# State products behind all value products, and the router in four column groups: one edit to a fused attention and mixture-of-experts kernel

## The chip, the cores and the metric

The kernel runs on one core of a Trainium2 chip. The metric is the device time of one execution in microseconds (us). A program on one core has five engines that work from their own instruction queues: TensorE (PE in the profile; PEld are its weight loads), VectorE (DVE), ScalarE (ACT), GpSimd (POOL) and SyncE (SP, which here issues DMAs only). Each queue is worked off in order; queues meet only at semaphores.

## The reference

Two sequences of 1024 tokens with 256 channels go through one block that is modulated by a vector `c`: layer norm, linear attention with decay (16 heads of 16 channels, in chunks of 128 tokens), a gated norm and a projection, a residual; then a second layer norm, a router, 16 experts of which each token takes 4, and a shared expert.

```python
def step(S, qkv):                       # one chunk of 128 tokens
    qi, ki, vi = qkv
    scores = jnp.einsum('bthd,bshd->bhts', qi, ki) * D[None]
    o_intra = jnp.einsum('bhts,bshd->bthd', scores, vi)
    o_inter = jnp.einsum('bthd,bhde->bthe', qi * decay_q[None, :, :, None], S)
    S_new = lam_C[None, :, None, None] * S + jnp.einsum('bshd,bshe->bhde', ki * decay_k[None, :, :, None], vi)
    return (S_new, o_intra + o_inter)
...
x = x + ga * attention(layernorm(x) * (1 + ca) + sa)
h = layernorm(x) * (1 + cb) + sb
router_logits = h @ gate_w.T            # 16 experts
topk_w, topk_idx = jax.lax.top_k(softmax(router_logits), 4)
shared = shared_expert(h) * sigmoid(h @ shared_gate_vec.T)
x = x + gb * (shared + sum over the 4 chosen experts of weight * expert(h))
```

## The kernel before

The 2048 tokens are 16 tiles of 128 (`NT = 16`), the tiles of the two sequences in turn. Everything is float32. A float32 product is several passes in the trace: each product of the code shows as two rows of MATMUL, a transpose as one.

**The attention loop.** All engines run `for s in range(NT + 8)` and call their parts with a lag: in step `s`, PE does the first transposes for tile `s`, the scores of tile `s - 2`, attention (`attend`) of tile `s - 3`, the output projection (`project_y`) of tile `s - 5`, the transposes of the second norm's rows (`transpose_h2`) of tile `s - 6` and the router (`router_logits`) of tile `s - 7`. What stands ahead of what on an engine is the order of the calls in that loop, written by hand. A tile below 0 or above 15 is skipped, so the steps from 16 on have ever less attention work, and halves of the shared expert's products (`hidden_fill`, `hidden_next`, line 1406) fill them.

**`attend(k)`** makes the output of tile `k` in `o_bank`. Line 1296 is 16 products of the values with the masked scores, each 32 columns wide and put at partitions 0, 32, 64 or 96 of the bank, so four of them stand in four column groups of the array. For `k >= 2` line 1293 adds two products over the full array with the state of the sequence; they stand between the first 8 and the last 8 of the others. Its end releases ACT, which copies `o_bank` to `oP` (line 519, `copy_o`). Behind it on PE come the router, `new_state` (line 1311), the first transposes of another tile (line 1214), and `output_rows` (line 1326), which needs `oP` and turns it back into rows in `y_bank`.

**`y_bank`** is shared by `output_rows`, `transpose_h2`, `transpose_o`, `project_y` and the router, one after the other, each waiting until the one before has been copied out.

**`router_logits(k)`** (line 1388) holds 128 columns of `h2T` (128 tokens) and streams the 32 columns of the router's weights, twice for the two halves of the channels. DVE copies 17 columns per tile (`copy_logits`, line 961), takes the top 8 (`top_experts`, 967), their indices (`expert_index`, 973), and one step later turns four indices into a one-hot table and a mask (`copy_choice` 979, `choice_onehot` 987, `choice_mask` 995).

**Behind the loop** PE counts the tokens of each expert out of the masks (`count_tokens`, lines 1462 to 1467). DVE makes slots of the counts, then 64 pairs of one-hot rows (lines 1072 and 1073), PE adds them up (1475), DVE makes `token_of` and `choice_of`, and with these GpSimd gathers the rows for 79 jobs of the experts. The jobs and the last sums take the rest of the time.

Of the kernel before, what the change touches and what calls it, by code (L numbers as in the profile page):

```python
# [23 lines left out]
P = 128  # L24
# [27 lines left out]
RW = 32  # L52
ROWS_HELD = 10
RESULTS = 4
CODE_BITS = 14

# [7 lines left out]
def build(nc, x, Wq, Wk, Wv, Wo, Wg1, Wg2, norm_w, c, wmod, router_w, expert_gu, expert_d, shared_gu, shared_d,  # L64
# [5 lines left out]
    with ExitStack() as ctx, ExitStack() as attention, ExitStack() as routing:  # L70
# [29 lines left out]
        choice = sb("choice", [P, NT, TOPK])  # L100
        onehot = sb("onehot", [P, NT, TOPK, E], BF16)
# [318 lines left out]
        def _(act):  # L420
# [212 lines left out]
            act.wait_ge(logits_done, NT)  # L633
# [153 lines left out]
        def _(dve):  # L787
# [168 lines left out]

            def copy_logits(k):
                if not live(k):
                    return
                dve.wait_ge(logits_ready, k + 1)  # L960
                dve.tensor_copy(logits[:, row_tile(k), :], y_bank[:, 0:E + 1]).then_inc(logits_done, 1)

            def top_experts(k):
                if not live(k):
                    return
                dve.wait_ge(logits_done, k + 1)
                dve.max(top8[:, row_tile(k), :], logits[:, row_tile(k), 0:E]).then_inc(top_done, 1)
# [7 lines left out]
            def copy_choice(k):  # L975
                if not live(k):
                    return
                dve.wait_ge(index_done, k + 1)
                dve.tensor_copy(choice[:, row_tile(k), :], top8_i[:, row_tile(k), 0:TOPK]).then_inc(choice_done, 1)

            def choice_onehot(k):
                if not live(k):
                    return
                dve.wait_ge(choice_done, k + 1)
                if k == 0:
                    dve.wait_ge(iota_done, 5)
                dve.tensor_tensor(onehot[:, row_tile(k), :, :], iota_f[:, 0:E].unsqueeze(1).to_broadcast([P, TOPK, E]),
                                  choice[:, row_tile(k), :].unsqueeze(2).to_broadcast([P, TOPK, E]), ALU.is_equal).then_inc(onehot_done, 1)

            def choice_mask(k):  # L990
                if not live(k):
                    return
                dve.wait_ge(onehot_done, k + 1)
                with nc.allow_low_precision(reason="counts up to 4 are exact in bfloat16"):
                    dve.tensor_reduce(mask[:, row_tile(k), :], onehot[:, row_tile(k), :, :].rearrange("p k e -> p e k"), AX.X, ALU.add).then_inc(masks_done, 1)
# [7 lines left out]

            for s in range(NT + 8):
# [3 lines left out]
                copy_choice(s - 8)  # L1008
                rotate_cos(s - 1)
                choice_onehot(s - 8)  # L1010
                choice_mask(s - 8)
# [22 lines left out]
                expert_index(s - 7)  # L1034
                decay_queries(s - 1)

            for b in range(B):
# [125 lines left out]
        def _(pe):  # L1163
# [110 lines left out]
            def attend(k):  # L1274
# [15 lines left out]
                for r in range(NR):  # L1290
                    if k >= B and r == 1:
                        for i in range(NR):
                            pe.matmul(o_bank[:, i * P:(i + 1) * P], state[b][:, i, :], qdT[b][:, i, :], start=(i == 1), stop=(i == 0))  # L1293
                    for j in range(PAIR):
                        for g in range(HG):
# [3 lines left out]
                                             stop=(j == PAIR - 1 and (r == 1 or k < B)))  # L1299
# [15 lines left out]
            def output_rows(k):  # L1315
# [3 lines left out]
                at_least(pe, logits_done, k - 3)  # L1319
# [9 lines left out]
            def transpose_o(k):  # L1329
# [4 lines left out]
                if not live(k - 2):  # L1334
                    at_least(pe, o_g_done, min(k + 2, NT))
                    at_least(pe, logits_done, k - 2)
# [7 lines left out]
            def project_y(k):  # L1344
# [6 lines left out]
                if not live(k):  # L1351
                    at_least(pe, h2T_done, k - 1)
                    at_least(pe, o_g_done, min(k + 2, NT))
                    at_least(pe, logits_done, k - 2)
# [5 lines left out]
            def transpose_h2(k):  # L1360
# [4 lines left out]
                if not live(k + 3):  # L1365
                    at_least(pe, logits_done, k)
# [7 lines left out]
            def router_logits(k):  # L1374
                if not live(k):
                    return
                pe.wait_ge(h2T_done, k + 1)
                if k == 0:
                    pe.wait_ge(w_r_in, 16)
                at_least(pe, x2_done, min(k + 3, NT))  # L1380
                if not live(k + 2):
                    at_least(pe, oT_done, min(k + 3, NT))
                    at_least(pe, h2T_done, k + 1)
                    at_least(pe, o_g_done, min(k + 4, NT))
                    at_least(pe, logits_done, k)
                t = row_tile(k)
# [269 lines left out]
```

## Time and profile before

| | |
|---|---|
| median of 3 runs | 515.35 us (515.07 to 517.74) |
| the profiled execution | 515.25 us |
| its span in the trace | 513.4 us |
| attention loop with all engines at work | about 60 to 158 us of the span |
| its last steps, with the shared expert as filling | 158 to 208.6 us |
| routing tables | 208.6 to 252 us |
| experts' jobs, then the last sums | 252 to 513 us |
| TensorE's share of the span | 490.1 us busy (95%) |
| VectorE's | 304.3 us busy (59%) |

The shares are means over stages with different limits. A row of the trace's timeline is a group of like instructions: start, time from the first's start to the last's end, engine, line, tile, shape, count, and in brackets how long the engine had stood idle before and what released it. Matmuls overlap: the end of one lies behind the start of the next, so what a group costs the engine is the time from its start to the start of the next group.

### The profile page before, as it was taken

The page shows a single profiled execution, that of the slowest core. Times are in us where ns is not written, and L with a number is a line of the kernel's source. Part 1 is how long each engine was busy: PE and PEld are TensorE (multiplying, and loading weights), DVE is VectorE, ACT ScalarE, POOL GpSimd, SP SyncE. Part 2 cuts the span into 40 slices and gives each one's busy share as a digit, 9 for nine tenths or more (in the row PEclk, how much of TensorE's full clock was granted, in tenths as well). Part 3 has the DMA queues.
Part 4 walks back from the last instruction along what each step waited for, and adds up shares of the span by engine and source line. Part 5 has one row for each costly group of instructions (what it writes and reads, how often), then busy time and mean ns, then how long its engine had stood idle before and what let it go on. Part 6 is the DMA issues. An engine that isn't in the chain of part 4 may idle for free.

```text
span 513.4 us, 9700 instructions
## 1 busy us (share of the span) xinstructions
PE 490.1 (95%) x2770; PEld 320.9 (62%) x2770; DVE 304.3 (59%) x866; ACT 208.2 (41%) x550; POOL 321.2 (63%) x326
## 2 busy tenths in 40 slices
PE   5889999999999889998899999999999999999996
PEld 3255666666666445655577777777777776655645
DVE  1479999899899544799522222222222222279996
ACT  2355565565564235223334334334334433324030
POOL 2337988788786465032677777777777777665140
PEclk9989999999999899999999999999999999999999
DMA  8949100000000001740233333333333333329901
GB/s 273 363 139 396 41 11 13 21 12 11 23 11 22 12 10 31 141 77 0 63 94 104 103 102 104 103 104 102 103 103 102 104 103 103 102 83 352 322 32 63
DMA packets 36507, 52.12 MB, mean 102 GB/s; under 512 B 6557, under 2 KB 29997, under 8 KB 36335
## 3 DMA queue, kind: packets, MB, share of 16 engines
q1 hardware_dynamic: 27759, 28.96, 18.4%
q0 software_dynamic: 7584, 20.72, 13.0%
q10 hardware_dynamic: 1120, 1.87, 1.1%
q8 instruction: 26, 0.43, 0.3%
q14 instruction: 18, 0.15, 0.1%
HBM read 36.98 MB, written 14.56 MB: 100 GB/s over the span
## 4 chain that ended last, share of the span: by engine, by line
PE 84%; DVE 10%; DMA 2%; issue 2%; POOL 1%; ACT 1%; SPq 0%; DVEq 0%; POOLq 0%; ACTq 0%
PE score_bank L1536 18%; PE score_bank L1406 11%; PE o_bank L1554 7%; PE y_bank L1554 6%; PE x_bank L1227 6%; PE v_bank L1241 5%; PE score_bank L1529 3%; DVE row_hot L1072 3%; PE o_bank L1296 3%; PE score_bank L1270 3%; PE y_bank L1357 3%; DVE blk_hot L1073 2%; PE x_bank L1547 2%; PE o_bank L1293 2%; PE v_bank L1547 2%
## 5 line engine op out<-in xcount | busy, mean ns | idle before, releaser
L1100 DVE TENSOR_TENSOR hid<-sg,score_bank 128x176 f32<-128x176 f32 x79 | 26.6, 337 | 145.6 <-ACT sg L620 145.6
L1536 PE MATMUL score_bank<-w_gu,xeT 128*128 x316 | 106.7, 460 | 0.0
L764 POOL DMA_INDIRECT xg<-h_rows,token_of x79 | 77.7, 983 | 31.8 <-issue 22.6
L769 POOL DMA_INDIRECT y_rows<-ys,choice_of x79 | 78.0, 988 | 29.7 <-issue 20.1
L1406 PE MATMUL score_bank<-h2T,ws_gu 128*128 128x512 f32 x160 | 73.1, 602 | 1.6 <-issue 1.6
L736 POOL TENSOR_TENSOR s_hid<-s_silu,s_up 128x512 f32<-128x512 f32 (+1 forms) x24 | 35.2, 1475 | 53.8 <-ACT s_up L567 20.1
L1536 PEld LDWEIGHTS score_bank<-w_gu,xeT 128*128 128x128 f32 x316 | 53.8, 190 | 16.7
L703 POOL TENSOR_TENSOR rms<-ss_eps,half_neg 128x16 f32<-128x16 f32 x16 | 46.5, 2909 | 19.3 <-DVE ss_eps L922 19.1
L1406 PEld LDWEIGHTS score_bank<-h2T,ws_gu 128*128 128x128 f32 x160 | 29.5, 191 | 32.8 <-issue 32.6
L620 ACT ACTIVATE sg<-score_bank 128x176 f32<-128x176 f32 x79 | 25.1, 317 | 56.1 <-PE score_bank L1536 56.1
L1554 PE MATMUL o_bank<-w_d,hidT 88*128 x160 | 41.2, 379 | 0.0
L1554 PE MATMUL y_bank<-w_d,hidT 88*128 x156 | 40.1, 379 | 0.0
L883 DVE TENSOR_TENSOR probs_all<-score_bank,decay_t 128x512 f32<-128x512 f32 x64 | 39.6, 679 | 0.0
L1227 PE MATMUL x_bank<-w_qk,hT 128*128 128x512 f32 x64 | 33.4, 649 | 0.6 <-ACT hT L466 0.6
L1529 PE MATMUL score_bank<-ident,xg 128*128 128x128 f32 x158 | 30.8, 275 | 2.3 <-DMA xg<-h_rows,token_of 2.3
L685 POOL TENSOR_TENSOR rope_b<-qk,rope_t 128x256 f32<-128x256 f32 x16 | 17.7, 1108 | 22.6 <-ACT qk L475 22.6
L616 ACT COPY xeT<-score_bank 128x256 f32<-128x256 f32 x79 | 29.7, 376 | 2.9 <-PE score_bank L1529 2.3
L1241 PE MATMUL v_bank<-w_vg,hT 128*128 128x512 f32 x64 | 30.2, 594 | 0.0
L1529 PEld LDWEIGHTS score_bank<-ident,xg 128*128 128x128 f32 x158 | 21.4, 141 | 12.2 <-DMA xg<-h_rows,token_of 4.0
L1554 PEld LDWEIGHTS o_bank<-w_d,hidT 88*128 88x128 f32 x160 | 27.2, 190 | 2.3
L624 ACT COPY ys<-y_bank 128x256 f32<-128x256 f32 x39 | 14.5, 372 | 33.3 <-PE y_bank L1554 33.3
L1554 PEld LDWEIGHTS y_bank<-w_d,hidT 88*128 88x128 f32 x156 | 26.5, 190 | 2.1
(193 smaller groups left out, 896.9 us busy)
## 6 DMA issues: line engine op xcount, KB each, us to landing
w_gu<-y_rows SPq DMA_DIRECT2D x16, 512.0 KB, 6.5
w_gu<-in_expert_gu SPq DMA_DIRECT2D x1, 5632.0 KB
w_d<-in_expert_d SPq DMA_DIRECT2D x1, 2816.0 KB
h_rows<-h SPq DMA_DIRECT2D x16, 128.0 KB, 1.7
out_rows<-result SPq DMA_DIRECT2D x16, 128.0 KB, 1.7
x_all<-in_x SPq DMA_DIRECT2D x2, 640.0 KB, 8.5
ws_gu<-in_shared_gu SPq DMA_DIRECT2D x2, 640.0 KB, 8.0
xg<-h_rows,token_of POOLq DMA_INDIRECT x79, 2.8
```

Of the source, the lines that this page charges most:

```text
L616: act.copy(xeT[u % 2][:, :, :], bank[u % 2][:, 0:D].rearrange("p (k t) -> p k t", k=KC)).then_inc(xeT_done, 1)
L703: pool.tensor_tensor(rms[k % B][:, :], ss_eps[k % B][:, :], half_neg[:, :], ALU.pow).then_inc(rms_done, 1)
L736: pool.tensor_tensor(s_hid[:, m, 0:n], s_silu[m % 2][:, 0:n], s_up[m % 2][:, 0:n], ALU.mult).then_inc(s_hid_done, 1)
L764: pool.indirect_dma_start(xg[s % 4][:, :], None, h2_rows, bass.IndirectOffsetOnAxis(ap=token_of[:, s:s + 1], axis=0)).then_inc(gathered[s ...
L769: pool.indirect_dma_start(y_rows, bass.IndirectOffsetOnAxis(ap=choice_of[:, s:s + 1], axis=0), ys[s % 4][:, :], None).then_inc(y_stored[s ...
L883: dve.tensor_tensor(probs[k % B][:, g], score_bank[g][:, :, :], decay_t[:, g, :, :], ALU.mult).then_inc(probs_done, 1)
L1227: last = pe.matmul(x_bank[:, :], hT[k % B][:, c, :], w_qk[:, c, :], start=(c == 0), stop=(c == KC - 1))
L1241: last = pe.matmul(v_bank[:, :], hT[k % B][:, c, :], w_vg[:, c, :], start=(c == 0), stop=(c == KC - 1))
L1406: last = pe.matmul(bank[2 * (m % 2) + g], ws_gu[:, k, g, m * P:(m + 1) * P], h2T[:, k, q * 512:(q + 1) * 512], start=(k == 0), stop=(k == ...
L1529: last = pe.transpose(bank[u % 2][:, k * P:(k + 1) * P], xg[u][:, k * P:(k + 1) * P], ident[:, :])
L1536: last = pe.matmul(bank[2 + (u + 1) % 2][:, 0:2 * I_E], xeT[(u + 1) % 2][:, k, :], w_gu_flat[:, bass.ds(e * (KC * 2 * I_E) + k * 2 * I_E, ...
L1554: last = pe.matmul(bank[6 + (u + 1) % 2][:, 0:D], hidT[(u + 1) % 2][:, h, :], w_d_flat[:, bass.ds(e * (2 * D) + h * D, D)], start=(h == 0) ...
```

## The change

Two parts of PE's program change, and with the second the routing on DVE.

1. In `attend`, the two state products stand behind all 16 value products.
2. The router works on four tiles at a time, in steps 10, 14, 18 and 22. `router_products` holds 32 columns of weights per column group and streams 128 tokens of another tile through each group: 8 products. DVE copies the 128x128 result (`copy_products`). One step later PE transposes it once (`router_rows`) and DVE copies the rows of four tiles at once (`copy_logits`). For the last group both happen in step 22, with half of the shared expert's products between them. On DVE, `top_experts` and `expert_index` run per tile four steps later than before, and choice, one-hot and mask once per four tiles. For the last four tiles all of it stands behind the loop.

`output_rows` gets a wait on `x2_done` that the router's wait had covered before. The counts of `logits_done` become `routed(k)`.

```diff
@@ attend
                 for r in range(NR):
-                    if k >= B and r == 1:
-                        for i in range(NR):
-                            pe.matmul(o_bank[:, i * P:(i + 1) * P], state[b][:, i, :], qdT[b][:, i, :], start=(i == 1), stop=(i == 0))
                     for j in range(PAIR):
                         for g in range(HG):
                             last = pe.matmul(o_bank[PAD * g:PAD * (g + 1), r * P:(r + 1) * P],
...
-                                             stop=(j == PAIR - 1 and (r == 1 or k < B)))
+                                             stop=(j == PAIR - 1 and k < B))
+                if k >= B:
+                    for r in range(NR):
+                        last = pe.matmul(o_bank[:, r * P:(r + 1) * P], state[b][:, r, :], qdT[b][:, r, :], start=False, stop=(r == NR - 1))
@@ output_rows
                 pe.wait_ge(o_copied, k + 1)
-                at_least(pe, logits_done, k - 3)
+                at_least(pe, logits_done, routed(k - 3))
+                at_least(pe, x2_done, k - 1)
@@ router_logits
+                if live(k) and k % GROUP == GROUP - 1:
+                    router_products(k)
+                if live(k) and k % GROUP == 0 and k > 0:
+                    router_rows(k)
...
-                t = row_tile(k)
                 for c in range(KC):
-                    last = pe.matmul(y_bank[:, 0:RW], h2T[:, c, t * P:(t + 1) * P], w_r[:, c, :], start=(c == 0), stop=(c == KC - 1))
+                    for j in range(GROUP):
+                        t = row_tile(k + 1 - GROUP + j)
+                        last = pe.matmul(y_bank[RW * j:RW * (j + 1), 0:P], w_r[:, c, :], h2T[:, c, t * P:(t + 1) * P], start=(c == 0), stop=(c == KC - 1))
                 last.then_inc(logits_ready, 1)
+            def router_rows(k):
...
+                pe.wait_ge(logits_done, routed(k))
+                pe.transpose(y_bank[:, 0:P], logitsT[:, :], ident[:, :]).then_inc(logits_ready, 1)
@@ PE's loop
                 router_logits(s - 7)
                 hidden_next(s - 7, 0, [1])
+                last_rows(s - 7)
                 hidden_next(s - 7, 1, [0])
@@ DVE's functions
+            def copy_products(k):
+                if live(k) and k % GROUP == GROUP - 1:
+                    dve.wait_ge(logits_ready, routed(k + 1))
+                    dve.tensor_copy(logitsT[:, :], y_bank[:, 0:P]).then_inc(logits_done, 1)
...
+                dve.wait_ge(logits_ready, 2 * g + 2)
+                dve.tensor_copy(group_rows(logits[:, :, :], g),
+                                y_bank[:, 0:P].rearrange("p (j b e) -> p b j e", b=B, e=RW)[:, :, :, 0:E + 1]).then_inc(logits_done, 1)
...
+            def early(step, k):
+
+                if live(k, GROUP):
+                    step(k - GROUP)
@@ DVE's loop
-                copy_choice(s - 8)
+                early(copy_choice, s - 8)
...
-                copy_logits(s - 7)
+                copy_rows(s - 7)
...
-                top_experts(s - 7)
+                early(top_experts, s - 7)
...
-                expert_index(s - 7)
+                early(expert_index, s - 7)
...
+            copy_logits(NT)
+            for k in range(NT - GROUP, NT):
+                top_experts(k)
+            for k in range(NT - GROUP, NT):
+                expert_index(k)
+            copy_choice(LAST)
+            choice_onehot(LAST)
+            choice_mask(LAST)
```

On PE, in step 7, the first with a router (rows: line, operation, output and inputs, shape, count of products). Before:

```order
L1357 MATMUL y_bank<-w_og,oT 128x256 x2
L1296 MATMUL o_bank<-probs_all,v 32x128 x8
L1293 MATMUL o_bank<-qdT,state 128x128 x2
L1296 MATMUL o_bank<-probs_all,v 32x128 x8
L1388 MATMUL y_bank<-w_r,h2T 128x32 x2
L1311 MATMUL v_bank<-v,k_dec 128x128 x2
L1214 MATMUL x_bank<-ident,xn 128x128 x2
L1326 MATMUL y_bank<-ident,oP 128x128 x2
```

The same stretch of PE in the changed kernel, in step 10, which has the router's products of tiles 0 to 3:

```order
L1403 MATMUL y_bank<-w_og,oT 128x256 x2
L1338 MATMUL o_bank<-probs_all,v 32x128 x16
L1344 MATMUL o_bank<-qdT,state 128x128 x2
L1439 MATMUL y_bank<-h2T,w_r 32x128 x8
L1356 MATMUL v_bank<-v,k_dec 128x128 x2
L1259 MATMUL x_bank<-ident,xn 128x128 x2
L1372 MATMUL y_bank<-ident,oP 128x128 x2
```

In step 11 one transpose (line 1450) stands where line 1439 stands here, and in steps 7 to 9 and 12, 13 nothing does: the state products are followed by line 1356.

On PE at the end of the loop, from step 20's shared products to the first product of the count. Before:

```order
L1406 MATMUL score_bank<-h2T,ws_gu 128x512 x4
L1388 MATMUL y_bank<-w_r,h2T 128x32 x2
L1371 MATMUL y_bank<-ident,h 128x128 x2
L1397 MATMUL score_bank<-h2T,ws_gu_tail 128x512 x2
L1388 MATMUL y_bank<-w_r,h2T 128x32 x2
L1371 MATMUL y_bank<-ident,h 128x128 x2
L1406 MATMUL score_bank<-h2T,ws_gu 128x512 x2
L1388 MATMUL y_bank<-w_r,h2T 128x32 x2
L1406 MATMUL score_bank<-h2T,ws_gu 128x512 x4
L1462 MATMUL v_bank<-mask,before 128x256
```

The same stretch in the changed kernel:

```order
L1471 MATMUL score_bank<-h2T,ws_gu 128x512 x4
L1417 MATMUL y_bank<-ident,h 128x128 x2
L1462 MATMUL score_bank<-h2T,ws_gu_tail 128x512 x2
L1417 MATMUL y_bank<-ident,h 128x128 x2
L1471 MATMUL score_bank<-h2T,ws_gu 128x512 x2
L1439 MATMUL y_bank<-h2T,w_r 32x128 x8
L1471 MATMUL score_bank<-h2T,ws_gu 128x512 x2
L1450 MATMUL y_bank<-ident,logitsT 128x128
L1471 MATMUL score_bank<-h2T,ws_gu 128x512 x2
L1528 MATMUL v_bank<-mask,before 128x256
```

Two router products are gone, the third is the group's, and a transpose stands between the last two halves of the shared products.

On DVE at the end of the loop. Before, for the last tile:

```order
L961 COPY logits<-y_bank 128x17
L967 MAX top<-logits 128x8
L973 MAX_INDEX top_i<-top,logits 128x8
L979 CAST choice<-top_i 128x4
L987 TENSOR_TENSOR onehot<-iota_f,choice 128x64
L995 TENSOR_REDUCE mask<-onehot 128x16
```

In the changed kernel, from the copy of the last products on:

```order
L972 COPY logitsT<-y_bank 128x128
L989 MAX top<-logits 128x8
L995 MAX_INDEX top_i<-top,logits 128x8
L1002 CAST choice<-top_i 128x2x8
L1013 TENSOR_TENSOR onehot<-iota_f,choice 128x128 x2
L1026 TENSOR_REDUCE mask<-onehot 128x32 x2
L977 COPY logits<-y_bank 128x2x34
L989 MAX top<-logits 128x8 x4
L995 MAX_INDEX top_i<-top,logits 128x8 x4
L1002 CAST choice<-top_i 128x2x8
L1013 TENSOR_TENSOR onehot<-iota_f,choice 128x128 x2
L1026 TENSOR_REDUCE mask<-onehot 128x32 x2
```

The six kinds of instruction behind the last router product have become two rounds: one for the third group of tiles, then one for the last four.

## Rows read from the trace of the kernel before

**Rows 1.** The page, part 4: engines' shares of the chain that ended last.

```profile
PE 84%; DVE 10%; DMA 2%; issue 2%; POOL 1%; ACT 1%; SPq 0%; DVEq 0%; POOLq 0%; ACTq 0%
```

**Rows 2.** Three windows: length; busy time (instructions) of PE, PEld, DVE, ACT, POOL; granted clock; DMA.

```profile
107.30:117.00 9.70, 9.70 (x85) 6.33 (x84) 8.96 (x27) 5.68 (x16) 7.82 (x9) 1.00 0.04 15
...
171.57:176.01 4.44, 4.44 (x8) 2.10 (x8) 0.71 (x4) 1.08 (x2) 0.93 (x2) 0.62 0.00 0
...
210.12:252.09 41.97, 38.07 (x195) 24.55 (x194) 39.08 (x154) 10.88 (x22) 11.53 (x10) 1.00 0.31 56
```

**Rows 3.** Timeline of step 7, from `attend` to `output_rows`: PE, and ACT's copy.

```profile
68.43 0.64 PE L1296 MATMUL o_bank<-probs_all,v 128*32 128x128 f32 x16
69.01 0.71 PE L1293 MATMUL o_bank<-qdT,state 128*128 128x128 f32 x4
69.65 0.64 PE L1296 MATMUL o_bank<-probs_all,v 128*32 128x128 f32 x16
70.22 0.63 PE L1388 MATMUL y_bank<-w_r,h2T 128*128 128x32 f32 x4
70.69 0.69 PE L1311 MATMUL v_bank<-v,k_dec 128*128 128x128 f32 x4
71.22 0.38 PE L1214 MATMUL x_bank<-ident,xn 128*128 128x128 f32 x2
71.44 0.38 PE L1326 MATMUL y_bank<-ident,oP 128*128 128x128 f32 x2
...
70.36 0.37 ACT L519 COPY oP<-o_bank 128x256 f32<-128x256 f32 x1 [1.54 <-PE o_bank L1296]
```

**Rows 4.** Timeline of PE: `attend` of tile 1, without state; four passes between others.

```profile
41.84 1.08 PE L1296 MATMUL o_bank<-probs_all,v 128*32 128x128 f32 x32
42.85 0.71 PE L1311 MATMUL v_bank<-v,k_dec 128*128 128x128 f32 x4
43.40 0.27 PE L1214 MATMUL x_bank<-ident,xn 128*128 128x128 f32 x1
...
73.10 0.60 PE L1256 MATMUL o_bank<-ident,rot 128*128 128x128 f32 x4
```

**Rows 5.** Timeline of step 17: PE's `attend` and `output_rows`, DVE's copy of the logits.

```profile
163.98 0.65 PE L1296 MATMUL o_bank<-probs_all,v 128*32 128x128 f32 x16
...
167.11 0.30 PE L1326 MATMUL y_bank<-ident,oP 128*128 128x128 f32 x1 [0.41 <-DVE logits L961]
...
166.79 0.17 DVE L961 COPY logits<-y_bank 128x17 f32<-128x17 f32 x1
```

**Rows 6.** Timeline of step 15: PE's start of `attend`, and DVE around it.

```profile
146.16 0.64 PE L1296 MATMUL o_bank<-probs_all,v 128*32 128x128 f32 x16
...
145.43 0.75 DVE L987 TENSOR_TENSOR onehot<-iota_f,choice 128x64 bf16<-128x64 f32 x1
...
146.41 0.42 DVE L939 TENSOR_TENSOR x_all<-y_bank,x_all 128x256 f32<-128x256 f32 x1
...
148.22 0.14 DVE L955 TENSOR_SCALAR minus_mean<-mv 128x1 f32<-128x1 f32 x1
```

**Rows 7.** Timeline of steps 20 to 22: PE, then DVE behind the last router product.

```profile
198.76 0.53 PE L1388 MATMUL y_bank<-w_r,h2T 128*128 128x32 f32 x4
199.71 0.41 PE L1371 MATMUL y_bank<-ident,h 128*128 128x128 f32 x2 [0.42 <-issue]
...
204.68 0.53 PE L1388 MATMUL y_bank<-w_r,h2T 128*128 128x32 f32 x4
205.04 3.68 PE L1406 MATMUL score_bank<-h2T,ws_gu 128*128 128x512 f32 x8
208.56 0.27 PE L1462 MATMUL v_bank<-mask,before 128*128 128x256 bf16 x1
...
205.24 0.17 DVE L961 COPY logits<-y_bank 128x17 f32<-128x17 f32 x1 [0.32 <-PE y_bank L1388]
...
206.40 0.26 DVE L995 TENSOR_REDUCE mask<-onehot 128x16 bf16<-128x64 bf16 x1
```

More of the change, by code:

```diff
@@ L54, with routed @@
 RESULTS = 4
+GROUP = P // RW
+GROUPS = NT // GROUP
 CODE_BITS = 14
+def routed(tiles):
+    return tiles // GROUP + (tiles - 1) // GROUP if tiles > 0 else 0
 def at_least(eng, semaphore, value):
@@ L100, in build @@
         choice = sb("choice", [P, NT, TOPK])
+        logitsT = sb("logitsT", [P, P])
         onehot = sb("onehot", [P, NT, TOPK, E], BF16)
@@ L975, in copy_choice @@
             def copy_choice(k):
-                if not live(k):
+                if not (live(k) and k % GROUP == GROUP - 1):
                     return
+                g = k // GROUP
                 dve.wait_ge(index_done, k + 1)
-                dve.tensor_copy(choice[:, row_tile(k), :], top8_i[:, row_tile(k), 0:TOPK]).then_inc(choice_done, 1)
+                dve.tensor_copy(group_rows(choice[:, :, :], g), group_rows(top8_i[:, :, :], g)[:, :, :, 0:TOPK]).then_inc(choice_done, 1)
             def choice_onehot(k):
-                if not live(k):
+                if not (live(k) and k % GROUP == GROUP - 1):
@@ L990, in choice_mask @@
             def choice_mask(k):
-                if not live(k):
+                if not (live(k) and k % GROUP == GROUP - 1):
                     return
-                dve.wait_ge(onehot_done, k + 1)
-                with nc.allow_low_precision(reason="counts up to 4 are exact in bfloat16"):
-                    dve.tensor_reduce(mask[:, row_tile(k), :], onehot[:, row_tile(k), :, :].rearrange("p k e -> p e k"), AX.X, ALU.add).then_inc(masks_done, 1)
+                g = k // GROUP
+                for b in range(B):
+                    t = b * NCH + GROUP // B * g
+                    dve.wait_ge(onehot_done, B * g + b + 1)
+                    with nc.allow_low_precision(reason="counts up to 4 are exact in bfloat16"):
+                        dve.tensor_reduce(mask[:, t:t + GROUP // B, :], onehot[:, t:t + GROUP // B, :, :].rearrange("p j k e -> p j e k"),
+                                          AX.X, ALU.add).then_inc(masks_done, 1)
@@ L1007, in _ @@
                 statistics(s - 5, 2, [6, 7])
[L1008 removed]
+                early(copy_choice, s - 8)
                 rotate_cos(s - 1)
[L1010 to L1011 removed]
+                early(choice_onehot, s - 8)
+                early(choice_mask, s - 8)
                 statistics(s - 2, 1, [1, 2])
@@ L1374, in router_logits, with router_products @@
             def router_logits(k):
-                if not live(k):
-                    return
+                if live(k) and k % GROUP == GROUP - 1:
+                    router_products(k)
+                if live(k) and k % GROUP == 0 and k > 0:
+                    router_rows(k)
+            def router_products(k):
                 pe.wait_ge(h2T_done, k + 1)
-                if k == 0:
+                if k == GROUP - 1:
                     pe.wait_ge(w_r_in, 16)
```

48 lines of the change are left out of this document (32 added, 16 removed).

## The prediction, made before the changed kernel ran

> **What bounds the kernel now.** I read the page's chain first: 84% of it is PE, 10% DVE [rows 1]. So in most places a microsecond off PE counts, and in some only one off DVE does. Windows cut at the starts of `attend` say which. A step of the full attention loop takes 9.70 us, in all of which PE is busy; DVE is busy for 8.96 of them, GpSimd for 7.82 [rows 2]. PE sets this stage, and what it saves counts until another engine's result comes too late. From the count of the tokens to the first job, DVE has 39.08 busy of 41.97 us and makes everything in a row [rows 2]: there the moment at which the count starts is what matters. The jobs behind it aren't touched and shift as a whole.
>
> The timeline then gives the steps' inner spacing. Since passes overlap, I count from start to start. In step 7 [rows 3]: 8 value products 0.58, state products 0.64, 8 value products 0.57, router 0.47, `new_state` 0.53, first transposes 0.22, together 3.01 us from `attend` to `output_rows`.
>
> **Part 1, the state products.** All 16 value products in one piece take 1.01 (32 passes), not 0.58 + 0.57 [rows 4]. Four passes over the full array that follow column groups take 0.55 [rows 4]; in the middle, with column groups behind them too, 0.64 [rows 3]. Four full passes that follow full ones have 0.11 each, 0.44 together (0.60 less the last pass's 0.27, by three) [rows 4]. So each change between column groups and the full array costs 0.1 to 0.2 us, and one there and one back go. New, without a router: 1.01 + 0.55 + 0.44 + 0.22 = 2.22. Old without a router: 3.01 - 0.47 + 0.02 = 2.56.
>
> **The wait that is next.** `output_rows` needs `oP`. `attend` would end at 1.01 + 0.71 = 1.72 [rows 4]. ACT starts 0.07 behind the end (70.29, 70.36) and takes 0.37 [rows 3], so `oP` stands at 2.16. PE resumes 0.15 behind what it waits for (166.96, 167.11) [rows 5]: 2.31. So I take 2.31 where 2.22 would be possible; between no wait and twice this one the gain per step moves by 0.09. Everything behind `output_rows` is tied to it as before, on PE as on the others.
>
> **Part 2, the router.** Per step, against the old 3.01 or 2.56:
> - Steps 5 and 6 had no router: 2.56 to 2.31, 0.25 each, 0.50.
> - Steps 7, 8, 9, 12, 13 lose it: 3.01 to 2.31, 0.70 each, 3.50.
> - Steps 10 and 14 have the group's products. Their shape, 128 rows, 32 columns, 128 streamed, is that of 8 value products: 0.57 [rows 3]. They stand between full products, so both changes come back: 1.01 + 0.64 + 0.57 + 0.55 + 0.22 = 2.99. Gain 0.04 together. Bounds for the products: 0.50, half of what 32 such passes take [rows 4], and 1.76, if their 16 passes don't overlap (0.11 each).
> - Step 11 has one transpose, 0.11, and `output_rows` waits until DVE has copied the four tiles' rows. DVE comes to that behind `minus_mean`, which ends 2.20 behind the start of `attend` (148.36, 146.16) [rows 6]; with no one-hot ahead of the residual some 0.1 earlier. With a copy of 0.23 (between 0.17 for 17 values and 0.37 for 256 on ACT) and 0.15 to resume: 2.48. Gain 0.53.
> - Step 15 has the same, and on DVE the first group's two one-hots and two masks, twice as wide, ahead of the residual. The old single one-hot took 0.75 there [rows 6]; a second and the second mask make the copy about 0.9 later: 3.45, a loss of 0.44. Between 0.3 (they fit in) and 1.6 more.
> - Step 16 has no first transposes: 2.79 to 2.31, 0.48.
> - Step 17: 163.98 to 167.11 is 3.13, with waits on the residual and on the copy of the logits [rows 5]. Both belong to the router's use of `y_bank`. New 2.31, gain 0.82; DVE's masking of scores behind it ends this stretch, and it hangs on `output_rows`.
> - Steps 18 and 19: group products for a router, then a transpose and its copy for a router and its copy. Nothing.
> - Step 20: `transpose_h2` waited for the router and its copy out of `y_bank`, 198.76 to 199.71 [rows 7]. Both go: 0.95. The next one waits on ScalarE and GpSimd work that begins behind the copy of this one, so it moves along, and step 21's router is under that wait and brings nothing more.
> Sum 0.50 + 3.50 + 0.04 + 0.53 - 0.44 + 0.48 + 0.82 + 0.95 = 6.38 us.
>
> **What it costs behind the loop.** Let R be the last router product's start, 204.68. Before, its masks are done at 206.66, and PE counts at 208.56, R + 3.88, only because 8 passes of the shared expert are ahead [rows 7]: the single tile's selection was hidden. In the changed kernel the group's products take 0.66 (0.57 and the change of shape), four shared passes 1.76 (3.52 for 8) [rows 7], so the transpose starts at R + 2.42 and is there at 2.76. By then DVE has its first round (copy of the products, one tile's top and index, choice, two one-hots, two masks) to finish, 8 instructions of the 0.24 worked out below, 1.9 us from R + 0.9 on, so the second begins at R + 2.9. One tile's chain of six kinds takes 1.42 (205.24 to 206.66) [rows 7], 0.24 for each. The second round has 8 instructions more, none waiting for the one ahead: between 0.11 and 0.24 each, I take 0.17, 1.36. Masks at R + 2.9 + 1.42 + 1.36 = 5.68, count at 5.83. PE has its last shared passes done at R + 4.3 and stands for 1.5 us. Loss 1.95, bounds 1.5 and 2.9 (wider instructions included). I put 2.2, for the count's own products may run slower behind a wait. Nothing hides it: the chain behind the count is DVE's. PE's shared passes behind it are cover for DVE before and after.
>
> DVE sheds 12 copies of logits, and most of its choices, one-hots and masks, in the loop; it isn't the bound there, so that is nothing in itself. `mean` waits and stores of h2 are untouched. No DMA is moved.
>
> **Sum.** 515.25 (the profiled execution; span 513.4 and 1.85 around it) - 6.38 + 2.2 = 511.07. The median of the runs is 0.1 above that execution: 511.2 us, 0.8% faster.
>
> **Rivals.**
> - *VectorE sets the pace.* It is idle for only 0.74 of 9.70 us [rows 2], and a step is to become 9.0. For it: a one-hot that took 0.75 under GpSimd's work [rows 6]. Against: it sheds a copy, a choice, a one-hot and a mask per step, and from `output_rows` on nothing changes. If only 0.4 of the 0.70 can be had in seven steps (7 to 9, 11 to 13, 16), that is 2.1 less, 513.3. The Trainium skill, "TensorEngine Tiling (Array Packing)", section "PSUM Bottleneck", says that once tiling speeds up TensorE the copies out of PSUM may become the bound; no run here shows it yet.
> - *The clock.* After PE's wait at 170 us, 171.57 to 176.01 had a granted clock of 0.62, between the two levels, 1.2 and 2.4 GHz [rows 2]: at the full one it would be 4.44 x 0.62 = 2.75 us, 1.7 less. The new wait ahead of the count may do the same to the count's products and what follows: up to 1.7 more, 512.9. If instead the old fall goes away: 509.5. The Trainium skill, "TensorE: Matmul & The Clock Gate", Part 1, says that idling brings the array back to the lower clock; the trace agrees for the one wait named, with 0.62.
> - *The groups don't overlap*, and the change doesn't do what it says: 16 passes of 0.11 are 1.76, not 0.57, four times 1.2 more: 516.0. Against it stand the value products of the same shape [rows 3].
> - *Slower: the selection of the last four tiles.* 14 instructions on DVE in a row with PE waiting. If each were held up by GpSimd as the one-hot of step 15, 0.75, they'd take 10.5, the count would come at R + 13.5, a loss of 9.7, and the time 518.6. It decides from a loss of 6.4, 0.52 per instruction; the chain in that place had 0.24, with GpSimd idle.
>
> **Chances.** Forecast 0.64, VectorE 0.13, clock 0.12, no overlap 0.05, slow selection 0.06. A measurement of this kernel tells 0.5%, 2.6 us, from no change. The forecast's own range, 509.5 to 512.7 (waits at `oP` 0.7 either way, step 15 by 1, selection by 0.7), is faster; VectorE and clock are split at 512.8: faster 0.69, same 0.25, slower 0.06. For 8 in 10 the range takes in these two: 509.2 to 513.6.
>
> **What the profile after would show.** Steps of the loop of 9.0 instead of 9.70 us in five of nine, 9.7 in steps 10 and 14, more in 15. 32 passes of line 1338 in about 1.01. A small wait of PE on `oP` (line 527's copy) in each step. Line 1439's 16 passes in 0.57. The first count product 5.8 behind the last group's first router product, and PE idle ahead of it. It would be wrong if PE shows waits elsewhere in the steps, on DVE above all, if line 1439 takes over a microsecond, or if the count comes more than 7 us behind.

## The result, and the profile after

| | before | changed |
|---|---|---|
| median, 4 runs each | 515.86 us (515.07 to 517.74) | 508.82 us (507.56 to 510.50) |
| ratio | | 0.987, 95% interval 0.983 to 0.990 |
| profiled execution | 515.25 | 509.9 |
| its span | 513.4 | 508.1 |

The change gains 7.0 us, 1.4%, more than the 4.2 forecast, and the time lies 0.4 us under the range. The page of the changed kernel begins so (busy time and share of the span; granted clock in 40 slices; the chain that ended last):

```profile
span 508.1 us, 9664 instructions
...
PE 480.8 (95%) x2774; PEld 314.2 (62%) x2774; DVE 294.2 (58%) x830; ACT 208.7 (41%) x550; POOL 322.6 (63%) x326
...
PEclk9989999999999999999999999999999999999999
...
PE 74%; DVE 11%; issue 5%; POOL 4%; DMA 3%; SPq 2%; ACT 1%; DVEq 0%; POOLq 0%
```

The share of PE says nothing: 95% before and after. Windows cut at the starts of `attend` show what was gained where. Columns as in [rows 2]; the lines are steps 7, 10, 11, 15, 16 and 17, then the stretch to the last group's products, from there to the count, and from the count to the first job:

```profile
67.94:76.89 8.95, 8.95 (x82) 5.85 (x81) 8.07 (x23) 5.70 (x16) 8.17 (x8) 1.00 0.05 17
94.80:104.50 9.70, 9.70 (x97) 6.32 (x96) 8.04 (x20) 5.70 (x16) 7.85 (x9) 1.00 0.04 15
104.50:113.69 9.19, 9.19 (x82) 5.97 (x81) 8.36 (x23) 5.82 (x16) 7.85 (x9) 1.00 0.05 17
141.30:151.40 10.10, 9.46 (x82) 6.00 (x81) 9.31 (x27) 5.72 (x15) 7.66 (x9) 1.00 0.05 15
151.40:158.95 7.55, 7.42 (x76) 4.95 (x75) 7.16 (x21) 3.94 (x11) 6.59 (x7) 1.00 0.05 17
158.95:168.38 9.43, 6.76 (x68) 4.10 (x67) 5.64 (x17) 2.55 (x7) 4.74 (x5) 1.00 0.05 17
168.38:195.83 27.45, 25.26 (x121) 12.72 (x120) 8.79 (x39) 11.72 (x27) 18.12 (x21) 1.00 0.07 21
195.83:201.13 5.30, 4.38 (x26) 1.88 (x26) 4.34 (x29) 1.91 (x4) 0.00 (x0) 1.00 0.72 144
201.13:243.53 42.40, 39.23 (x224) 25.92 (x225) 39.32 (x156) 10.53 (x21) 10.55 (x9) 1.00 0.29 53
```

Steps 7 to 9, 12 and 13 take 8.95 instead of 9.72 [rows 2 has 9.70 for one of them], with PE busy throughout. The group's step is as long as before, step 15 is longer, and in it PE is busy for only 9.46 of 10.10 us. Step 17 answers to the stretch from 163.98 to 176.01 of before: 12.03 us, with the lowered clock [rows 2] in it; here it is 9.43 at full clock.

The timeline of PE and ACT in step 8 answers to [rows 3]:

```profile
76.89 1.08 PE L1338 MATMUL o_bank<-probs_all,v 128*32 128x128 f32 x32
77.90 0.71 PE L1344 MATMUL o_bank<-qdT,state 128*128 128x128 f32 x4
78.45 0.61 PE L1356 MATMUL v_bank<-v,k_dec 128*128 128x128 f32 x4
78.89 0.38 PE L1259 MATMUL x_bank<-ident,xn 128*128 128x128 f32 x2
79.11 0.40 PE L1372 MATMUL y_bank<-ident,oP 128*128 128x128 f32 x2
...
78.65 0.37 ACT L527 COPY oP<-o_bank 128x256 f32<-128x256 f32 x1 [1.37 <-PE o_bank L1344]
```

From start to start 1.01, 0.55, 0.44, 0.22: to the hundredth the 2.22 that the prediction worked out without a wait on `oP`. The wait on `oP` isn't there: the copy ends at 79.02, and `output_rows` starts at 79.11, where it would have been anyhow.

Behind the loop, timeline of PE and then of DVE; it answers to [rows 7]:

```profile
195.83 0.65 PE L1439 MATMUL y_bank<-h2T,w_r 128*32 128x128 f32 x16
196.40 1.98 PE L1471 MATMUL score_bank<-h2T,ws_gu 128*128 128x512 f32 x4
198.22 0.27 PE L1450 MATMUL y_bank<-ident,logitsT 128*128 128x128 f32 x1
198.33 1.88 PE L1471 MATMUL score_bank<-h2T,ws_gu 128*128 128x512 f32 x4
201.13 0.28 PE L1528 MATMUL v_bank<-mask,before 128*128 128x256 bf16 x1 [0.92 <-DVE mask L1026]
...
197.85 0.64 DVE L1026 TENSOR_REDUCE mask<-onehot 128x32 bf16<-128x128 bf16 x2
198.53 0.23 DVE L977 COPY logits<-y_bank 128x68 f32<-128x68 f32 x1
198.79 0.41 DVE L989 MAX8 top<-logits 128x8 f32<-128x16 f32 x4
...
200.44 0.64 DVE L1026 TENSOR_REDUCE mask<-onehot 128x32 bf16<-128x128 bf16 x2
```

The 16 passes in column groups take 0.57, as the value products did. DVE's second round goes from 198.53 to 201.08, and PE waits 0.92 for its end. The count comes 5.30 behind the products; before it was 3.88.

**Where the time went.** Lead of the changed kernel's profile over that of before, from the starts in both timelines:

| place | lead, us | gained since the line above |
|---|---|---|
| `attend` of tile 0, untouched work | 0.47 | 0.47 |
| of tile 4, behind steps 5 and 6 | 0.49 | 0.02 |
| of tile 12, behind steps 7 to 14 | 4.86 | 4.37 |
| of tile 13, behind step 15 | 4.47 | -0.39 |
| of tile 14, behind step 16 | 5.03 | 0.56 |
| of tile 15, behind step 17 | 7.63 | 2.60 |
| last router products | 8.85 | 1.22 |
| count | 7.43 | -1.42 |
| first job's rows | 7.37 | -0.06 |
| end of the span | 5.3 | -2.1 |

The last line isn't due to the order of work: PE stood still for the third gather of rows. PE in the changed kernel's profile, idle time and releaser in brackets:

```profile
244.72 0.44 PE L1595 MATMUL score_bank<-ident,xg 128*128 128x128 f32 x2 [0.78 <-DMA xg<-h_rows,token_of]
244.99 1.35 PE L1602 MATMUL score_bank<-w_gu,xeT 128*128 x4
248.15 0.44 PE L1595 MATMUL score_bank<-ident,xg 128*128 128x128 f32 x2 [1.80 <-DMA xg<-h_rows,token_of]
```

Before and in the repetition below the 1.80 is missing. Two of the three other executions, at about the same mean clock, took 507.56 and 507.74, some 2.2 us less than the profiled one, which fits.

### The profile page after: what moved, and what is told of

Its sections match the earlier page's. It is cut to its first block, busy times and chain, and to the rows that moved or that the text cites. A ratio compares the mean times of both kernels' runs of the same rounds, so it can differ in the third digit from the quotient of the medians.

```text
span 508.1 us, 9664 instructions
## 1 busy us (share of the span) xinstructions
PE 480.8 (95%) x2774; PEld 314.2 (62%) x2774; DVE 294.2 (58%) x830; ACT 208.7 (41%) x550; POOL 322.6 (63%) x326
## 4 chain that ended last, share of the span: by engine, by line
PE 74%; DVE 11%; issue 5%; POOL 4%; DMA 3%; SPq 2%; ACT 1%; DVEq 0%; POOLq 0%
PE score_bank L1602 17%; PE score_bank L1471 11%; PE o_bank L1620 6%; PE y_bank L1620 6%; PE x_bank L1272 4%; DVE row_hot L1117 4%; PE v_bank L1286 3%; PE score_bank L1595 3%; PE score_bank L1315 2%; PE y_bank L1403 2%; PE o_bank L1338 2%; DVE blk_hot L1118 2%; DMA xg<-h_rows,token_of 2%; PE x_bank L1613 2%; PE v_bank L1613 2%
## 5 line engine op out<-in xcount | busy, mean ns | idle before, releaser
L1471 PEld LDWEIGHTS score_bank<-h2T,ws_gu 128*128 128x128 f32 x160 | 29.3, 190 | 33.1 <-issue 32.9
L632 ACT COPY ys<-o_bank 128x256 f32<-128x256 f32 x40 | 14.9, 373 | 31.7 <-PE o_bank L1620 31.7
```

What stands on the lines that cost most here:

```text
L1471: last = pe.matmul(bank[2 * (m % 2) + g], ws_gu[:, k, g, m * P:(m + 1) * P], h2T[:, k, q * 512:(q + 1) * 512], start=(k == 0), stop=(k == ...
```

## The experiments

My theory after the result: the order of work gives about 5.5 us, and the clock that didn't fall at 170 us the rest. Rivals: the gain is all of one part; it comes of the state products' later place and not of the change of array shape; the fall at 170 us has nothing to do with PE's wait there. The ratios are against executions of the kernel before: 22 for e1 to e4 (median 515.87), 19 for e5 to e8 (515.66), 11 for e9 and e10 (516.80).

| run | median | ratio (95%) | what |
|---|---|---|---|
| e1 | 515.13 | 0.999 (0.996 to 1.001) | the kernel before |
| e2 | 510.10 | 0.989 (0.985 to 0.993) | state products only |
| e3 | 512.83 | 0.994 (0.991 to 0.997) | router only |
| e4 | 510.06 | 0.987 (0.984 to 0.991) | the changed kernel |
| e5 | 513.51 | 0.995 (0.992 to 0.997) | changed, state products split |
| e6 | 509.20 | 0.986 (0.982 to 0.990) | changed, masks over two steps |
| e7 | 507.30 | 0.983 (0.980 to 0.987) | changed, last selection early |
| e8 | 512.23 | 0.993 (0.990 to 0.995) | before, shared half in the wait |
| e9 | 508.57 | 0.984 (0.978 to 0.988) | changed, shared half in the wait |
| e10 | 505.69 | 0.979 (0.975 to 0.983) | changed, with the edits of e6, e7 and e9 |

**The kernel before and the changed one again.** No edit.

> The kernel before, unchanged, for the spread of its time and of its mean granted clock. If the fall of TensorE's clock behind the wait at about 170 us belongs to the old order of work, every execution has a mean clock of about 0.993, as the one with the profile had, and the profile shows again a stretch of about 4.4 us below the full clock in step 18. If it comes by chance, part of the executions has 0.997 and is 1.5 to 2 us faster than the others. If the gain of the changed kernel was all in the order of work and none in the clock, executions of one clock differ from those of the other by less than 0.5 us.

> The changed kernel, unchanged, for its spread. Two things vary in what was seen so far: the mean granted clock (0.992 in one of four executions) and how soon the first gathers of rows land ahead of the experts' jobs (2 us in the profiled execution). By chance in both kernels: the clock is 0.992 or 0.997 in part of the executions here too, in about the same share as in the kernel before. By order of work: nearly all executions at 0.997.

Of the 64 executions of the kernel before in these experiments, 4 had a mean clock of 0.999 or 1.0 and took 512.2 to 513.6 us; the 60 others had 0.993 or less: 38 at 0.991 to 0.993 took 514.3 to 516.8, and 22 below that 516.8 to 520. Of 10 of the changed kernel, 6 had 0.995 to 0.997 and took 507.6 to 509.9, and 4 had 0.990 to 0.992 and took 510.5 to 511.3. So an execution with a lower mean clock takes longer in either kernel, and the lower means are rarer in the changed one, but not gone. The windows of step 17, `attend` of tile 14 to that of tile 15, show it: before again, then changed again (clock in the third column from the end).

```profile
163.37:175.42 12.05, 9.18 (x71) 5.16 (x71) 7.54 (x24) 2.54 (x7) 4.84 (x5) 0.86 0.04 14
```

```profile
159.29:170.16 10.87, 8.20 (x68) 4.70 (x67) 5.61 (x17) 2.55 (x7) 4.70 (x5) 0.84 0.04 14
```

The same code of the changed kernel took 9.43 in its first profile and 10.87 here: 1.44 us of clock. With a fall in both, the order of work gains 12.05 - 10.87 = 1.18 in this step, not 2.60. All other steps agree to 0.03 between the two profiles.

Every fall of the clock in the twelve profiles has the same size. In windows of 1 us, what each of the 21 falls takes from the full clock adds up to 1.70 or 1.71 us; from the rows it is 4.44 x 0.38 = 1.69 [rows 2] or 10.87 x 0.16 = 1.74. That is 0.0033 of a whole execution, so the mean clock counts the falls: about 1.0 is none, 0.997 one, 0.993 two, 0.990 three. By this count nearly all executions of the kernel before had two falls or more, and 6 of 10 of the changed kernel had one.

**The state products alone.** The edit of `attend` in the diff ahead of the prediction, without the rest.

> Only the state products moved behind the value products, the router per tile as before. If changes between column groups and the full array are what is saved, each step from 7 to 15 takes 9.37 instead of 9.72 us (1.01 + 0.55 + 0.44 + 0.44 + 0.22 = 2.66 from the start of attend to output_rows instead of 3.01), and the kernel is about 4 us faster than before. If VectorE sets the pace of the loop, the steps stay above 9.6 us, TensorE waits on VectorE in them, and the gain is below 1.5 us.

Steps 7 and 9 take 9.38, step 8 9.52, steps 10 to 15 9.38 to 9.42 against 9.72: the saving is 0.2 to 0.34 in each, and the forecast shape of the step holds. Its profile had the full clock throughout, and step 17 took 10.26. Time 5.8 us below the kernel before; at equal clock 508.9 to 509.1 against 512.2 and 512.5 at a mean of 1.0, 3.4 us. Step 6 is a miss that both profiles of the changed kernel share: 9.56 instead of 9.27 before. In it `transpose_h2` waits 0.56 on DVE's `o_g`. There VectorE does set the pace, as the rival said, in one step; in step 8 `output_rows` starts 0.11 later than in step 7.

**The router alone.** All of the diff but `attend`.

> Only the router changed, the state products in the middle as before. Steps 7 to 9, 12 and 13 are to take 9.25 instead of 9.72 us, step 15 about 0.4 us more than before, the wait ahead of transpose_h2 in step 20 to be gone (1.0 to 1.2 us), and 1.4 us lost ahead of the count: about 2.5 to 3 us faster than before. If the whole gain of the changed kernel came from the state products, this one is no faster than before or slower by the 1.4 us of the tail.

Steps 7 to 9, 12, 13 take 9.27, steps 10 and 14 9.71 and 9.70, step 15 10.10, the count comes 5.31 behind the products. Ratio 0.994: 3.0 us. Both parts are worth having. In the steps without a router they add: 9.72 less 0.34 less 0.45 is 8.93, measured 8.95. In the whole they don't: from `attend` of tile 0 to the count, e3 is 3.2 us shorter than the kernel before and e2 4.8, of which about 1.4 is clock; 3.2 and 3.4 are more than the 5.5 of both. The group's step shows one place where they don't. Windows of e3, step 9 and step 10:

```profile
89.14:98.41 9.27, 9.27 (x82) 5.89 (x81) 8.00 (x19) 5.70 (x16) 7.84 (x9) 1.00 0.05 17
98.41:108.12 9.71, 9.71 (x98) 6.34 (x97) 8.04 (x20) 5.70 (x16) 7.85 (x9) 1.00 0.05 15
```

Here the group's products come right behind value products in column groups and cost 0.44. In the changed kernel they stand between full products and cost 0.75 (9.70 less 8.95): there the group pays the return that the state products have saved. No run has the group's products between value products and state products.

**The state products split.**

```diff
                 for r in range(NR):
+                    if k >= B and r == 1:
+                        pe.matmul(o_bank[:, 0:P], state[b][:, 0, :], qdT[b][:, 0, :], start=False, stop=False)
...
                 if k >= B:
-                    for r in range(NR):
-                        last = pe.matmul(o_bank[:, r * P:(r + 1) * P], ...
+                    last = pe.matmul(o_bank[:, P:2 * P], state[b][:, 1, :], qdT[b][:, 1, :], start=False, stop=True)
```

> The changed kernel with one state product in the middle of the value products and one behind them: the same products, but one more return between column groups and the full array. If each such return costs 0.33 us, the steps of 8.95 us become 9.25 to 9.3 (those without a router on TensorE), 13 tiles have it, and the kernel is about 4 us slower than the changed one: about 513 to 514 us. If what the state products gained was their later place (their operands ready, a wait gone), half of it stays: steps of 9.1, and 2 us slower.

Windows of step 8 and step 10:

```profile
79.44:88.73 9.29, 9.29 (x81) 5.87 (x81) 7.92 (x19) 5.71 (x16) 8.26 (x10) 1.00 0.04 14
98.02:108.06 10.04, 10.04 (x98) 6.34 (x97) 8.04 (x20) 5.71 (x16) 7.86 (x9) 1.00 0.04 15
```

Steps 7 to 9, 12, 13 take 9.28 or 9.29 instead of 8.95, the group's 10.04 instead of 9.70. With as many products and half of them at the old place, all of the 0.33 is back, not half. So it is the return between column groups and the full array that costs, not how many full products stand there. What in the engine makes it cost that, no run shows. Time 3.5 to 4.7 us above the two medians of the changed kernel; 4 had been expected.

**One-hots and masks over two steps.** On VectorE, sequence 0's in step 15 as before, sequence 1's one step later, behind the next rotation:

```diff
-                early(choice_onehot, s - 8)
-                early(choice_mask, s - 8)
+                early(choice_onehot, s - 8, [0])
+                early(choice_mask, s - 8, [0])
+                early(choice_onehot, s - 9, [1])
+                early(choice_mask, s - 9, [1])
```

> The changed kernel with the one-hots and masks of a group split over two steps of VectorE, as much per step as the kernel before had. If step 15 takes 10.1 us because VectorE comes to the copy of the logits too late behind two one-hots and two masks, it takes 9.2 to 9.4 here, as step 11 does (9.19), and step 16 no more than 0.1 more: 0.7 us faster than the changed kernel. If the rows' transpose or its wait on TensorE is what costs, step 15 stays near 10.

Step 15 takes 9.25, step 16 7.57 (7.55). The timeline of DVE in step 15, first of the changed kernel, then of this one:

```profile
140.58 1.55 DVE L1013 TENSOR_TENSOR onehot<-iota_f,choice 128x128 bf16<-128x128 f32 x2
142.06 0.64 DVE L1026 TENSOR_REDUCE mask<-onehot 128x32 bf16<-128x128 bf16 x2
142.63 0.40 DVE L947 TENSOR_TENSOR x_all<-y_bank,x_all 128x256 f32<-128x256 f32 x1
```

```profile
140.36 0.82 DVE L1013 TENSOR_TENSOR onehot<-iota_f,choice 128x128 bf16<-128x128 f32 x1
141.21 0.39 DVE L1026 TENSOR_REDUCE mask<-onehot 128x32 bf16<-128x128 bf16 x1
141.51 0.42 DVE L947 TENSOR_TENSOR x_all<-y_bank,x_all 128x256 f32<-128x256 f32 x1
```

Relative to the start of `attend` (141.30 and 141.08) the residual starts at 1.33 and 0.43: 0.90, of which 0.85 reaches the step. Behind the loop 0.14 is lost again: the count comes 5.44 behind the last group's products, not 5.30. The median of 4 executions can't show the difference of 0.7: two of them had a mean clock of 0.993.

**The last selection early.** The third group's five kinds of instruction go ahead of the last copy of products on DVE, and `router_rows(NT)` between the two products of a shared half on PE:

```diff
-                hidden_next(s - 7, 0, [1])
-                last_rows(s - 7)
+                hidden_next(s - 7, 0, [1], lambda: router_rows(NT))
...
+                if s == LAST + 7:
+                    top_experts(LAST - GROUP)
+                    expert_index(LAST - GROUP)
+                    copy_choice(LAST - GROUP)
+                    choice_onehot(LAST - GROUP)
+                    choice_mask(LAST - GROUP)
                 copy_rows(s - 7)
```

> The changed kernel with the third group's selection ahead of the last copy of products on VectorE, and the last transpose between the two products of the next shared half. The count then starts 4.3 to 4.6 us behind the last group's products instead of 5.3. If VectorE's chain behind the count is what follows, the first job comes 0.7 to 1.0 us earlier too; if TensorE's shared products set it, nothing is gained.

The count comes 4.45 behind the products, 0.85 sooner, and the whole of it reaches the rest of the chain: `choice_of` starts 37.81 us behind the count in the changed kernel's profile (201.13 to 238.94) and 37.81 behind it here (200.41 to 238.22). So nothing on PE behind the count takes it back.

**A shared half in the wait.** In both kernels, the first half of the shared expert's products goes to `x_bank`, free by then, and needs no masked scores any more. ScalarE reads it from there (not shown); on PE:

```diff
-                        last = pe.matmul(bank[2 * (m % 2) + g], ws_gu[:, k, g, m * P:(m + 1) * P], ...
+                        last = pe.matmul(bank[4] if i + g == 0 else bank[2 * (m % 2) + g], ws_gu[:, k, g, m * P:(m + 1) * P], ...
...
-                if i < 4:
+                if i == 0:
+                    pe.wait_ge(ws_in, 16 * 7)
+                    pe.wait_ge(qk_done, NT)
+                    pe.wait_ge(h2T_done, 2 * SHARED_T - 1)
+                elif i < 4:
```

> The kernel before with the first shared half put into x_bank, so that it runs in TensorE's wait of 1.65 us at 170 us instead of behind it. If that wait lets the clock fall, the fall in step 18 is gone: the mean granted clock is 0.999 or 1.0 in most executions where the kernel before has 0.993, and the stretch from attend of tile 14 to attend of tile 15 takes 7.7 to 8.5 us instead of 12.03, of which 2.6 is the work moved into the wait and 1.8 the clock: about 4 us faster than before. If the fall has another cause, the clock stays at 0.993 and the gain is 2.6 us or less.

> The changed kernel with the first shared half put into x_bank, as in the kernel before with that edit. The stretch from attend of tile 14 to that of tile 15 took 9.43 us without a fall of the clock and 10.87 with one; here it is to take 7.0 to 7.3 always (9.43 less 1.72 for the shared half and less the rest of the wait), 2.3 us faster than the changed kernel's fast executions, and no mean clock is below 0.995 on its account: falls in the first 35 us can stay. If the wait isn't what lets the clock fall, part of the executions is again near 0.992.

Windows of step 17, of e8 and then of e9 with two windows of its first 35 us:

```profile
163.05:171.51 8.46, 7.24 (x71) 4.53 (x71) 7.54 (x24) 2.54 (x7) 4.83 (x5) 1.00 0.06 19
```

```profile
161.35:168.89 7.54, 6.52 (x67) 4.07 (x66) 5.64 (x17) 2.54 (x7) 4.74 (x5) 1.00 0.06 21
20.00:25.00 5.00, 5.00 (x9) 1.18 (x8) 0.84 (x2) 2.16 (x5) 0.79 (x1) 0.67 1.08 360
30.00:35.00 5.00, 5.00 (x25) 3.08 (x26) 4.90 (x12) 1.71 (x6) 0.00 (x0) 0.66 0.01 2
```

With the wait filled, step 17 is 8.46 instead of 12.03 and 12.05, and the clock stays up there, in all three profiles with this edit. That doesn't show that the wait is what lets the clock fall: in five of the nine profiles without the edit there is no fall there either (once in the changed kernel, e2, e5, e6, e7), and in four there is (twice in the kernel before, e3, e4). The mean clocks weren't what I expected: 5 of 8 at 0.995 to 0.997 in e8, where the kernel before had none of 64, but none of 6 above 0.993 in e9. Other falls come elsewhere. In the first 35 us, before any of these edits, there are none to two of them; with none, `attend` of tile 0 starts at 32.9 or 33.1 us, with one at 33.7 to 34.7, with two at 36.3 to 36.8. And in e4, e8, e9 and e10 there is one behind PE's waits for the first gathers. The windows of e4 there, then of e10, which has no other:

```profile
248.00:250.00 2.00, 2.00 (x6) 1.33 (x5) 0.34 (x1) 1.39 (x3) 1.38 (x2) 0.50 0.37 115
```

```profile
20.00:35.00 15.00, 12.67 (x85) 5.70 (x83) 12.20 (x38) 7.57 (x19) 6.93 (x8) 1.00 0.61 190
240.00:245.00 5.00, 5.00 (x17) 3.23 (x18) 0.34 (x1) 2.59 (x5) 3.48 (x4) 0.66 0.36 105
```

So the mean clock counts falls and doesn't tell one place from the other, and how often the fall at 170 us occurs in each kernel I know from the profiles alone. Step 17 of e9 was expected at 7.0 to 7.3 and took 7.54: what goes is the wait of 1.65 and little more. The times: e8 is 3.4 us below the kernel before, where 4 had been expected. e9's median lies 0.3 and 1.5 us below the two of the changed kernel, and not 2.3 below those of its executions with the higher clock; at a mean clock of 0.992 or 0.993, five of its executions took 507.2 to 510.4, against 510.5 and 510.6 of two of the changed kernel.

**All together.**

> The changed kernel with all three: the third group's selection and the last transpose early, one-hots and masks over two steps, the first shared half in the wait. If the three gains (0.85, 0.85 and 2.3 us) lie on one chain behind each other, they add: 4.0 us below the changed kernel, 505 us at median. If the early selection and the shared half compete for the same time of TensorE, 1 us of it is lost.

505.69 us, where 505 had been expected; 11.1 us below the kernel before, ratio 0.979. The three gains stand beside each other in its profile: step 15 9.24, step 17 7.55, count 4.44 behind the products. The median is 3.1 to 4.4 us below the changed kernel's two.

## Why the prediction was too careful

Two steps of it failed. The first is the clock at step 17, which the sum put at nothing and which only a rival had: the fall at 170 us that the kernel before had in both its profiles was missing in the changed kernel's first profile, 1.44 us. The second is the cost behind the loop, put at 2.2 us and measured at 1.42. The order of work alone gives 5.54 us, worked out below, which from 515.25 is 509.7 and within the range. Two of the first four executions took 507.56 and 507.74, below the range, and pulled the median there. That is in part the luck of four executions: the repetition had a median of 510.06, inside the range.

- **Part 1, and the cost of a return between shapes: right.** 2.22 was worked out and 2.22 measured, and e5 shows that the return itself is the 0.33.
- **"The wait that is next": wrong, small.** I put 0.09 per step for `oP`; there is none in steps 7 to 14. The gain was 0.77 per step and not 0.70. In my sum I took 0.15 for PE to resume, from a case in which PE had stood still; here the copy's end and the start of `output_rows` are 0.09 apart with the first transposes still going through. This error (0.30 in steps 7 to 14) and steps 5 and 6 below (0.48 the other way) partly cancel.
- **Steps 5 and 6, 0.50: wrong.** 0.02, since step 6 loses 0.29 to DVE. I had read the other engines' room in a step from the middle of the loop [rows 2] and took it for these two as well.
- **Steps 10, 11, 14, 15, 16: right.** 0.01, 0.53, 0.01, -0.39 and 0.56 against 0.02, 0.53, 0.02, -0.44, 0.48. In step 11 `output_rows` starts 2.45 behind `attend`, where 2.48 had been worked out. The cause given for step 15 is what e6 took away.
- **Step 17, 0.82: mis-sized twice.** The order of work gave 1.18 (fall against fall) and the clock 1.44. I had the clock only as a rival, and there mostly as a loss; "if instead the old fall goes away: 509.5" was this case, in part of the executions. That it could go away through the change should have weighed more: the row with 0.62 stood behind a wait on PE in a stretch that the change rearranges.
- **Steps 18 to 22, 0.95: 1.22.** The 0.95 went as forecast. A wait of PE on DVE (0.94, now 0.55 on ACT) and the copy of the logits, both in step 19, gave about 0.6 more, and about 0.3 was lost at the next `transpose_h2`, which now waits 1.16 on ACT instead of 0.48.
- **The tail, -2.2: -1.42.** The largest error in the order of work. 14 instructions of the second round took 2.55 us, 0.18 each, where I had 2.78, and the round began at R + 2.70, not 2.9, since the first began at R + 0.71, not 0.9, and was done at R + 2.66. The count followed the masks by 0.05, not 0.15. And I had added 0.25 for a slower clock behind the wait, which stayed at 1.00.
- **The rivals.** VectorE set the pace in step 6 (0.56 of wait) and held up step 15; in steps 7 to 14 PE was busy throughout. The groups overlap (0.57, not 1.76), and the selection took 0.18 per instruction, far from the 0.52 at which it would have decided.

The clock fell behind the wait of 1.65 us at 170 us in four of the nine profiles that have it unfilled, behind the wait ahead of the count (0.92 in the changed kernel) in none, and behind the waits for the first gathers (0.88 and 0.84 in e4) in four of twelve. By the rule on idling ("TensorE: Matmul & The Clock Gate", Part 1, of the Trainium skill) each of these waits might bring the clock down. The rows agree for the one at 170 us and those for the gathers, in part of the executions, and not for the one ahead of the count.

Together, from the table of leads and with 1.18 for step 17: 0.02 + 4.37 - 0.39 + 0.56 + 1.18 + 1.22 - 1.42 = 5.54 us of order of work, where the forecast had 4.2, and 1.44 of clock in some executions, 6.98 with it. The differences of the medians, 7.0 and 5.8, lie near the two ends of that. (The 0.47 of the table's first line is work ahead of the change and isn't counted.)

What stays open: why the fall at 170 us is rarer with the new order. The wait there is as long as before (1.65 us in the changed kernel too), so its length alone doesn't decide. The mean clocks point at the state products: in e2, with these alone, 3 of 6 executions had no fall anywhere, in e3, with the router alone, none of 11 had fewer than two. No run shows why. Nor is it shown how many of the 170 us falls each kernel has, since an execution without a profile gives only their number over all places.

## What to carry to other kernels

Count from start to start at each change between column-grouped and full products: a return costs a third of a microsecond here, in a step that is otherwise without a gap, and it is free to avoid by putting like shapes together. When work is gathered into groups to save the engine that is the bound, nothing covers the last group's share: put the steps of its chain as early as they can go, and spread its side work over the steps that follow. A wait of TensorE can have two prices, its length and what the clock may lose behind it: with the one at 170 us filled, the step went from 12.03 to 8.46 in the kernel before, more than the 1.65 of the wait; in the changed kernel, whose first profile had no fall there, from 9.43 to 7.54.

## What the runs showed of the hardware

- Four products in four column groups (32 columns, 128 rows, 128 streamed, float32) take 0.11 us per pass of all four ((1.01 - 0.57) / 4), the same as one full pass. Between full products a block of column groups costs 0.33 us beside its passes, as the steps of e5 show (9.29 against 8.95). The router's group has 0.44 of passes; it costs 0.44 behind other column groups (e3) and 0.75 between full products.
- One fall of TensorE's clock costs 1.4 us in step 17 (10.87 against 9.43), with the same instructions in the same order. It comes in some executions of a program and not in others. Each of the 21 falls in the twelve profiles takes 1.70 or 1.71 us from the full clock, wherever it comes.
- PE waited 1.80 us for the third gather of rows in one profile of the changed kernel and not at all in the other.
